# Attention 2 and 3 of a four-layer chain: where the weight splits and key turns stand, and a second buffer for the output weights' parts

## The chip, the cores and the metric

One Trainium2 chip, one of its cores. The metric is the device time of one launch in microseconds. Times "shown" are medians over runs on the chip; durations inside the kernel come from one profiled execution.

## The reference, cut to what matters

A residual stream `x` of 2 batches x 256 tokens x 512 passes four gated attention steps and four gated feed-forward steps. The first step is a quantised product instead of an attention. The three attentions read a context of 2 x 512 x 512:

```
x = x + tanh(g_xattn[2]) * attention2(layernorm(x), ctx, mask)   # 32 heads, 8 key/value heads, dim 128, rotary, 512 keys
x = x + tanh(g_xattn[3]) * attention3(layernorm(x), ctx)         # 16 heads, 4 key/value heads, dim 96, 512 context + 256 own keys

q = heads(x @ wq); k = heads(ctx @ wk); v = heads(ctx @ wv)
p = softmax(q k^T / sqrt(dim) + mask)
out = concat(p v) @ wo
```

Attention 1 is like attention 3, with 8 key/value heads of dim 128 and RMS-normed queries and keys. All is float32. The kernel gets float32 accuracy out of bf16 matmuls: every operand is split into a high and a low bf16 part, and a product is three matmuls (lines 28 to 33: high x high, low x high, high x low).

## The kernel before, in words

The layers run one after the other; a class `Attention` (lines 328 to 1222) makes all three attentions. `norm=True` is attention 1, `rope=True` attention 2; names in the trace begin with `l1x`, `l2x`, `l3x`. Every engine has a loop of its own over the same numbered slots `s` (`tensor` line 635, `scalar` 815, `vector` 986, `gpsimd` 1084, `sync` 1134), and what each does in a slot is written out by hand; semaphores connect them, and nothing else sets the order. Every engine works strictly in the order of its loop.

A **round** is one key/value head with its four query heads, 16 slots; attention 2 has 8 rounds, attention 3 has 4. A half round `H` is one batch, 8 slots. A **unit** `u`, the work of one slot, is the softmax of 128 queries of one head over all keys; four units are a **quad** `q`, whose output is multiplied by v and by the output weights together. Work for a half round begins `LEAD` = 15 slots ahead of its first unit: `half_at(s, offset)` is true in slot 8H - 15 + offset.

The steps of unit `u` in attention 2:
- TensorE makes the scores in slot u (`pe_scores`).
- VectorE takes the max and adds the mask, `l2x_exp <- psum, l2x_mask` (line 918). It waits for GpSimd's low part of unit u-3, since the exponentials have three buffers.
- ScalarE makes the exponential (line 739) in slot u and scales it (line 753) in slot u+1; VectorE's reciprocal (line 941) is between them. ScalarE then rounds it to the high bf16 part, `l2x_probs` (line 747), and GpSimd makes the low part (line 1035) in slot u+2.
- VectorE transposes blocks of it (line 961, `l2x_prob_blocks`) in slot u+3, and SP's queue copies quads of them into `l2x_pT` (line 1132).
- TensorE multiplies with v (lines 580 to 582, from `PV` = 12 slots after the quad's first unit), ScalarE and VectorE split the result into `oT` parts (lines 760 and 967), and TensorE multiplies it with the output weights `wo` (`pe_output`, line 586). VectorE adds to x (line 979).

Beside the units:
- **Projections.** TensorE makes keys and values (per half round two blocks in attention 2, then two blocks of queries). `act_block` copies v high (line 672), `dve_block` makes v low (line 854) and multiplies keys and queries with cosines and sines (lines 858, 870, 886). GpSimd adds the halves (lines 1075 and 1082, `l2x_key_rows`, `l2x_query_rows`). The blocks stand at offsets `block_slots` = (1, 3, 5, 7).
- **Turns.** `turn_slots` gives the offsets at which keys (turn 0) and the two query tiles (turns 1 and 2) are transposed by TensorE (`pe_turn`, line 526), copied as high part by ScalarE (line 728) and as low part by VectorE (line 900).
- **Weight splits.** The weights of a round come by DMA as float32 (`round_weights` for q, k, v in three parts, `l2x_wo_raw` in two). ScalarE makes the high part (lines 780 and 788) and GpSimd the low part (lines 1040 and 1046) of each part. `split_parts` (line 794) says in which slot a part is split; `qkv_splits` and `wo_splits` map a slot's distance to a part, and `act_weights` also issues the DMA that loads the next raw weights.
- `wo_hi` and `wo_lo` are one pair of buffers. A split of round r therefore waits for the products of the round before with them (line 786, `wo_made`). The first part waits for all but two of them, the second part for all.

In a slot of ScalarE the order is: exp(s), scale(s-1), oT high, turns, v or block copies, weight splits, prob high(s-1). In one of VectorE: late adds to x, max(s), transpose(s-3), reciprocal(s-1), oT low, turns' low, blocks. In one of GpSimd: prob low(s-2), key or query halves, then the splits.

By slot of a round (s mod 16), in attention 2: oT is split in slots 1, 5, 9 and 13. The key turn is in slots 2 and 10, the first query turn in 4 and 12, the second in 6 and 14. v is copied in 2, 4, 10 and 12. The qkv splits are in 14, 2 and 3, and the wo splits in 0 and 1 (of the next round's numbering, 16r+16 and 16r+17). TensorE uses the weights of round r from slot 16r+19 on. In attention 3 the wo splits are in slots 16r+16 and 16r+18.

Of the kernel before, what the change touches and what calls it, by code (L numbers as in the profile page):

```python
# [9 lines left out]
BF16 = mybir.dt.bfloat16  # L10
ALU = mybir.AluOpType
ACT = mybir.ActivationFunctionType
AX = mybir.AxisListType

P = 128
D = 512
# [7 lines left out]
GROUP = 4  # L24
# [23 lines left out]
class Core:  # L48
# [25 lines left out]
    def sb(self, name, shape, dt=F32, ctx=None):  # L74
        return (ctx or self.ctx).enter_context(self.nc.sbuf_tensor(name, shape, dt))
# [252 lines left out]
class Attention:  # L328
# [17 lines left out]
    def __init__(self, core, tag, gate, heads, hd, latents, w_qkv, norm=False, rope=False):  # L346
# [12 lines left out]

        self.job_pieces = (2, 2, 4, 2, 2, 2, 4, 2) if latents else (3, 3, 2, 0, 3, 3, 2, 0)  # L360
        self.block_slots = (2, 3, 5, 6, 8) if latents else (1, 3, 5, 7)
        self.turn_slots = (9, 11, 13) if rope else (9, 13)
        self.turn_bank = 3 if rope else 5
        self.pv_pieces = (2, 2, 2, 0) if latents else (2, 2, 0, 0)
        self.pv_last = 2 if latents else 1
        self.heads_of_wo = (7, 7, 8, 8) if rope else (7, 7, 8, 9)
        self.wo_splits = {0: 0, 1: 1} if rope else {0: 0, 2: 1}
        self.qkv_splits = {0: 0, 4: 1, 5: 2} if rope else {0: 0, 3: 1, 5: 2}
        self.SCALED = 0 if rope else self.Q
        self.OPEN = self.Q - (self.TAIL if rope else self.FREE)  # L370
        self.XN = len(self.turn_slots)
# [214 lines left out]
    def pe_output(self, pe, q, h, s):  # L586
        c, HD = self.c, self.HD
# [26 lines left out]
        if h % 2 == 0:  # L614
            self.wait(pe, self.wo_lo, 2 * (q // 4) + h // 2 + 1)
        three(pe, c.bank(self.wo_bank(q, h)), [o[0:HD, h * P:(h + 1) * P] for o in self.oT[q % 2]],
              [w[0:HD, h, :] for w in self.wo], h == 0 or q < self.SCALED,
              h == GROUP - 1 or q < self.SCALED)\
            .then_inc(self.wo_made, 1)

# [161 lines left out]
    def act_split_wo(self, act, r, part):  # L782

        if part == 0:
            self.wait(act, self.wo_loaded, 16 * (r + 1))
        self.wait(act, self.wo_made, 4 * GROUP * r - (2 if part == 0 and r else 0))
        heads = slice(2 * part, 2 * part + 2)
        act.activation(self.wo[0][0:self.HD, heads, :], self.wo_raw[0:self.HD, heads, :], ACT.Copy)\
           .then_inc(self.wo_hi, 1)

    def split_parts(self, s):

        r, at = divmod(s + 18, 16)
        qkv = [(r, self.qkv_splits[at])] if 1 <= r < self.G and at in self.qkv_splits else []
        r, at = divmod(s - self.PV - 4, 16)
        wo = [(r, self.wo_splits[at])] if 0 <= r < self.G and at in self.wo_splits else []
        return qkv, wo

    def act_weights(self, act, s):

        qkv, wo = self.split_parts(s)
        for r, part in qkv:
            self.act_split_qkv(act, r, part)
        for r, part in wo:
            self.act_split_wo(act, r, part)
        r, at = divmod(s + 11, 16)
        if 1 <= r < self.G - 1 and at == 0:
            self.wait(act, self.qkv_lo, 3 * (r + 1))
            self.load_qkv(act, r + 1)
        r, at = divmod(s - self.PV - 8, 16)  # L810
        if 0 <= r < self.G - 1 and at == 0:
            self.wait(act, self.wo_lo, 2 * (r + 1))
            self.load_wo(act, r + 1)
# [228 lines left out]
    def pool_split_wo(self, pool, r, part):  # L1042
        heads = slice(2 * part, 2 * part + 2)
        self.wait(pool, self.wo_hi, 2 * r + part + 1)
        high, low = (w[0:self.HD, heads, :] for w in self.wo)
        pool.tensor_tensor(low, self.wo_raw[0:self.HD, heads, :], high, ALU.subtract).then_inc(self.wo_lo, 1)

    def pool_key_scale(self, pool, H):
# [115 lines left out]
    def run(self, w_o, extra):  # L1164
# [4 lines left out]
        with ExitStack() as st:  # L1169
            sb = lambda name, shape, dt=F32: c.sb(f"{self.tag}_{name}", shape, dt, st)  # L1170
            pair = lambda name, shape: [sb(f"{name}_{p}", shape, BF16) for p in ("hi", "lo")]
            self.wo_raw, self.wo = sb("wo_raw", [P, GROUP, D]), pair("wo", [P, GROUP, D])
            self.kT = [pair(f"kT{b}", [P, self.NK]) for b in range(2)]
            self.qT = [pair(f"qT{b}", [P, GROUP, SQ]) for b in range(2)]
            self.v = [pair(f"v{i}", [P, KB, HD]) for i in range(4)]
# [852 lines left out]
```

## Time and profile before

| | us |
|---|---|
| median of 3 runs | 1742.48 |
| lowest and highest run | 1740.25, 1743.17 |
| the profiled execution | 1740.48 |
| its span in the trace | 1738.7 |
| TensorE busy (share of the span) | 1557.3 (90%) |
| VectorE busy | 1199.9 (69%) |
| ScalarE busy | 1075.7 (62%) |
| GpSimd busy | 1014.5 (58%) |

The trace calls the engines PE (TensorE), DVE (VectorE), ACT (ScalarE), POOL (GpSimd) and SP (SyncE), and PEld is TensorE's weight load. The span is 1.8 us shorter than the execution's own time. Attention 2 lies between about 825 and 1314 us of the span, attention 3 between about 1345 and 1640. An L and a number is a line of the kernel. Lengths on one engine overlap a little with the next instruction, so the distance between two starts is what an instruction takes on its engine.

### The profile page before, as it was taken

The page shows a single profiled execution, that of the slowest core. Times are in us where ns is not written, and L with a number is a line of the kernel's source. Part 1 is how long each engine was busy: PE and PEld are TensorE (multiplying, and loading weights), DVE is VectorE, ACT ScalarE, POOL GpSimd, SP SyncE. Part 2 cuts the span into 40 slices and gives each one's busy share as a digit, 9 for nine tenths or more (in the row PEclk, how much of TensorE's full clock was granted, in tenths as well). Part 3 has the DMA queues.
Part 4 walks back from the last instruction along what each step waited for, and adds up shares of the span by engine and source line. Part 5 has one row for each costly group of instructions (what it writes and reads, how often), then busy time and mean ns, then how long its engine had stood idle before and what let it go on. Part 6 is the DMA issues. An engine that isn't in the chain of part 4 may idle for free. (4 is left out here: it accounts for less than half of the span.)

```text
span 1738.7 us, 27579 instructions
## 1 busy us (share of the span) xinstructions
PE 1557.3 (90%) x9560; PEld 930.5 (54%) x9560; DVE 1199.9 (69%) x2221; ACT 1075.7 (62%) x1922; POOL 1014.5 (58%) x702
## 2 busy tenths in 40 slices
PE   2798999999999999689789999999977889999778
PEld 0375666666666653335555555555423767675333
DVE  7446678787877787773566767676654577779664
ACT  1338878777788774331487877777771376657251
POOL 6627758667677664443466776577642266646261
PEclk9899999999999999899999999999998999999888
DMA  3214456465554455500145543554351156556510
GB/s 121 115 62 102 110 128 147 92 152 139 105 143 98 104 126 113 209 0 21 83 109 134 137 122 89 135 136 95 82 125 66 47 127 148 109 109 130 154 80 25
DMA packets 245610, 188.30 MB, mean 108 GB/s; under 512 B 23728, under 2 KB 237104, under 8 KB 238304
## 3 DMA queue, kind: packets, MB, share of 16 engines
q1 hardware_dynamic: 236624, 146.17, 36.0%
q10 hardware_dynamic: 8848, 40.37, 7.2%
q8 instruction: 77, 1.26, 0.3%
q14 instruction: 61, 0.50, 0.1%
HBM read 76.35 MB, written 1.05 MB: 45 GB/s over the span
## 5 line engine op out<-in xcount | busy, mean ns | idle before, releaser
L1035 POOL TENSOR_TENSOR l1x_probs<-l1x_exp,l1x_probs 128x768 bf16<-128x768 f32 x128 | 233.5, 1828 | 101.5 <-ACT l1x_probs L747 101.3
L1035 POOL TENSOR_TENSOR l2x_probs<-l2x_exp,l2x_probs 128x512 bf16<-128x512 f32 x128 | 163.7, 1282 | 128.4 <-ACT l2x_probs L747 128.4
L739 ACT ACTIVATE l1x_exp<-psum,l1x_exp_bias,l1x_q_scale 128x768 f32<-128x768 f32 x128 | 126.6, 989 | 118.7 <-DVE l1x_exp_bias L926 117.5
L31 PE MATMUL psum<-round_weights_hi,context_T_hi 128*128 128x256 bf16 (+1 forms) x640 | 172.2, 269 | 10.8 <-PEq L1577 6.1
L33 PE MATMUL psum<-round_weights_hi,context_T_lo 128*128 128x256 bf16 (+1 forms) x640 | 172.2, 269 | 0.0
L32 PE MATMUL psum<-round_weights_lo,context_T_hi 128*128 128x256 bf16 (+1 forms) x640 | 172.1, 269 | 0.0
L1040 POOL TENSOR_TENSOR round_weights_lo<-round_weights,round_weights_hi 128x1024 bf16<-128x1024 f32 (+1 forms) x60 | 124.3, 2076 | 70.7 <-ACT round_weights_hi L780 70.7
L1035 POOL TENSOR_TENSOR l3x_probs<-l3x_exp,l3x_probs 128x768 bf16<-128x768 f32 x64 | 116.5, 1824 | 75.5 <-ACT l3x_probs L747 75.5
L739 ACT ACTIVATE l2x_exp<-l2x_exp,l2x_exp_bias 128x512 f32<-128x512 f32 x128 | 91.8, 717 | 96.0 <-DVE l2x_exp_bias L918 94.7
L747 ACT ACTIVATE l1x_probs<-l1x_exp 128x768 bf16<-128x768 f32 x128 | 136.7, 1068 | 1.0
L924 DVE TENSOR_REDUCE l1x_score_max<-psum 128x1 f32<-128x768 f32 x128 | 121.8, 952 | 15.1 <-PE psum L33 14.9
L31 PE MATMUL psum<-round_weights_hi,x_normed_T_hi 128*128 128x256 bf16 (+2 forms) x320 | 101.5, 317 | 28.3 <-POOL round_weights_lo L1040 8.1
L979 DVE SCALAR_TENSOR_TENSOR x_state<-psum,l1x_gate_over_sum,x_state 128x512 f32<-128x512 f32 x128 | 95.2, 744 | 45.2 <-PE psum L33 43.1
L961 DVE STREAM_TRANSPOSE l1x_prob_blocks<-l1x_probs 128x768 f32<-128x768 f32 x128 | 124.1, 970 | 2.1 <-POOL l1x_probs L1035 1.2
L918 DVE CUSTOM_DVE_ANT_0 l2x_exp<-psum,l2x_mask 128x512 f32<-128x512 f32 x128 | 87.3, 682 | 31.3 <-POOL l2x_probs L1035 28.8
L31 PE MATMUL psum<-x_normed_T_hi,round_weights_hi 128*128 128x256 bf16 (+1 forms) x384 | 104.7, 273 | 0.5 <-DVE l3x_v_lo L854 0.5
L33 PE MATMUL psum<-x_normed_T_hi,round_weights_lo 128*128 128x256 bf16 (+1 forms) x384 | 104.6, 272 | 0.0
L32 PE MATMUL psum<-x_normed_T_lo,round_weights_hi 128*128 128x256 bf16 (+1 forms) x384 | 104.6, 272 | 0.0
L32 PE MATMUL psum<-round_weights_lo,x_normed_T_hi 128*128 128x256 bf16 (+2 forms) x320 | 101.4, 317 | 0.0
L33 PE MATMUL psum<-round_weights_hi,x_normed_T_lo 128*128 128x256 bf16 (+2 forms) x320 | 101.2, 316 | 0.0
L739 ACT ACTIVATE l3x_exp<-psum,l3x_exp_bias 128x768 f32<-128x768 f32 x64 | 57.6, 900 | 69.6 <-DVE l3x_exp_bias L929 69.6
L747 ACT ACTIVATE l2x_probs<-l2x_exp 128x512 bf16<-128x512 f32 x128 | 99.0, 773 | 1.2
(375 smaller groups left out, 4787.2 us busy)
## 6 DMA issues: line engine op xcount, KB each, us to landing
l1x_pT<-l1x_prob_blocks SPq DMA_DIRECT2D x504, 96.0 KB, 2.3
l2x_pT<-l2x_prob_blocks SPq DMA_DIRECT2D x504, 64.0 KB, 2.0
l3x_pT<-l3x_prob_blocks SPq DMA_DIRECT2D x248, 96.0 KB, 2.3
round_weights<-l_qkv_dram ACTq DMA_DIRECT2D x12, 1536.0 KB, 6.9
l1x_wo_raw<-l_wo_dram ACTq DMA_DIRECT2D x7, 1024.0 KB, 4.7
l2x_wo_raw<-l_wo_dram ACTq DMA_DIRECT2D x7, 1024.0 KB, 5.5
round_weights<-l_qkv_dram SPq DMA_DIRECT2D x4, 1536.0 KB, 10.2
l3f_w_raw<-l_w_dram SPq DMA_DIRECT2D x6, 1024.0 KB, 13.8
```

The costliest lines, as they stand in the source:

```text
L31: pe.matmul(out, lh, rh, start=first, stop=False)
L32: pe.matmul(out, lh, rl, start=False, stop=False)
L33: return pe.matmul(out, ll, rh, start=False, stop=last)
L739: act.activation(E[:], E[:] if self.rope else c.ps[:, lo:hi], ACT.Exp, bias=self.bias[:, i:i + 1], scale=scale, accum_out=self.sums[:, i:i ...
L747: act.activation(high, self.E[u % 3][:], ACT.Copy).then_inc(self.p_hi, 1)
L918: dve.tensor_tensor_reduce(out=self.E[u % 3][:], in0=c.ps[:, lo:hi], in1=self.mask[:, H % 2 * 2 + t, :], scale=-1.0, scalar=3.0e38, op0=AL ...
L924: dve.reduce_max(top, c.ps[:, lo:hi], AX.X).then_inc(self.max_done, 1)
L961: dve.transpose(out=self.blocks[q % 2][:, :, u % 4, :], in_=self.probs[u % 3][:].rearrange("p (j b) -> p j b", b=32)).then_inc(self.p_bloc ...
L979: dve.scalar_tensor_tensor(c.x[:, t, :], c.bank(self.wo_bank(q, h)), scale, c.x[:, t, :], ALU.mult, ALU.add).then_inc(self.x_done, 1)
L1035: pool.tensor_tensor(low, self.E[u % 3][:], high, ALU.subtract).then_inc(self.p_lo, 1)
L1040: pool.tensor_tensor(low, raw, high, ALU.subtract).then_inc(self.qkv_lo, 1)
```

## The change

- The parts of the output weights have two pairs of buffers in attention 2 and 3, used in turn by round. The second pair lies in the four tiles of normalised rows (`x_normed`), which are used only at an attention's start; each half of them is read as bf16. So ScalarE's wait for the products is for those of two rounds back.
- In these two attentions the wo splits move to slots 16r+10 and 16r+12, and the load of the next raw output weights from slot 16r+20 to 16r+14. Attention 1 keeps one pair and its slots.
- In attention 2 the three splits of the q, k, v weights go from slots 14, 2, 3 (mod 16) to 14, 0, 2.
- In attention 2 the key turn goes from slots 2 and 10 to 1 and 9, and the first query turn from 4 and 12 to 3 and 11. The second query turn stays.

```diff
@@ -359,13 +359,14 @@
 
         self.job_pieces = (2, 2, 4, 2, 2, 2, 4, 2) if latents else (3, 3, 2, 0, 3, 3, 2, 0)
         self.block_slots = (2, 3, 5, 6, 8) if latents else (1, 3, 5, 7)
-        self.turn_slots = (9, 11, 13) if rope else (9, 13)
+        self.turn_slots = (8, 10, 13) if rope else (9, 13)
         self.turn_bank = 3 if rope else 5
         self.pv_pieces = (2, 2, 2, 0) if latents else (2, 2, 0, 0)
         self.pv_last = 2 if latents else 1
         self.heads_of_wo = (7, 7, 8, 8) if rope else (7, 7, 8, 9)
-        self.wo_splits = {0: 0, 1: 1} if rope else {0: 0, 2: 1}
-        self.qkv_splits = {0: 0, 4: 1, 5: 2} if rope else {0: 0, 3: 1, 5: 2}
+        self.wo_splits = {0: 0, 2: 1}
+        self.wo_at = self.PV + 4 if norm else self.PV - 2
+        self.qkv_splits = {0: 0, 2: 1, 4: 2} if rope else {0: 0, 3: 1, 5: 2}
         self.SCALED = 0 if rope else self.Q
         self.OPEN = self.Q - (self.TAIL if rope else self.FREE)
         self.XN = len(self.turn_slots)
@@ -614,7 +615,7 @@
         if h % 2 == 0:
             self.wait(pe, self.wo_lo, 2 * (q // 4) + h // 2 + 1)
         three(pe, c.bank(self.wo_bank(q, h)), [o[0:HD, h * P:(h + 1) * P] for o in self.oT[q % 2]],
-              [w[0:HD, h, :] for w in self.wo], h == 0 or q < self.SCALED,
+              [w[0:HD, h, :] for w in self.wos[q // 4 % 2]], h == 0 or q < self.SCALED,
               h == GROUP - 1 or q < self.SCALED)\
             .then_inc(self.wo_made, 1)
 
@@ -783,16 +784,19 @@
 
         if part == 0:
             self.wait(act, self.wo_loaded, 16 * (r + 1))
-        self.wait(act, self.wo_made, 4 * GROUP * r - (2 if part == 0 and r else 0))
+        if self.norm:
+            self.wait(act, self.wo_made, 4 * GROUP * r - (2 if part == 0 and r else 0))
+        else:
+            self.wait(act, self.wo_made, 4 * GROUP * (r - 1))
         heads = slice(2 * part, 2 * part + 2)
-        act.activation(self.wo[0][0:self.HD, heads, :], self.wo_raw[0:self.HD, heads, :], ACT.Copy)\
+        act.activation(self.wos[r % 2][0][0:self.HD, heads, :], self.wo_raw[0:self.HD, heads, :], ACT.Copy)\
            .then_inc(self.wo_hi, 1)
 
     def split_parts(self, s):
 
         r, at = divmod(s + 18, 16)
         qkv = [(r, self.qkv_splits[at])] if 1 <= r < self.G and at in self.qkv_splits else []
-        r, at = divmod(s - self.PV - 4, 16)
+        r, at = divmod(s - self.wo_at, 16)
         wo = [(r, self.wo_splits[at])] if 0 <= r < self.G and at in self.wo_splits else []
         return qkv, wo
 
@@ -807,7 +811,7 @@
         if 1 <= r < self.G - 1 and at == 0:
             self.wait(act, self.qkv_lo, 3 * (r + 1))
             self.load_qkv(act, r + 1)
-        r, at = divmod(s - self.PV - 8, 16)
+        r, at = divmod(s - self.wo_at - 4, 16)
         if 0 <= r < self.G - 1 and at == 0:
             self.wait(act, self.wo_lo, 2 * (r + 1))
             self.load_wo(act, r + 1)
@@ -1042,7 +1046,7 @@
     def pool_split_wo(self, pool, r, part):
         heads = slice(2 * part, 2 * part + 2)
         self.wait(pool, self.wo_hi, 2 * r + part + 1)
-        high, low = (w[0:self.HD, heads, :] for w in self.wo)
+        high, low = (w[0:self.HD, heads, :] for w in self.wos[r % 2])
         pool.tensor_tensor(low, self.wo_raw[0:self.HD, heads, :], high, ALU.subtract).then_inc(self.wo_lo, 1)
 
     def pool_key_scale(self, pool, H):
@@ -1169,7 +1173,11 @@
         with ExitStack() as st:
             sb = lambda name, shape, dt=F32: c.sb(f"{self.tag}_{name}", shape, dt, st)
             pair = lambda name, shape: [sb(f"{name}_{p}", shape, BF16) for p in ("hi", "lo")]
-            self.wo_raw, self.wo = sb("wo_raw", [P, GROUP, D]), pair("wo", [P, GROUP, D])
+            self.wo_raw = sb("wo_raw", [P, GROUP, D])
+            self.wos = [pair("wo", [P, GROUP, D])] * 2
+            if not self.norm:
+                self.wos[1] = [c.xn[:, 2 * i:2 * i + 2, :].bitcast(BF16).rearrange("p t (m n) -> p (t m) n", n=D)
+                               for i in range(2)]
             self.kT = [pair(f"kT{b}", [P, self.NK]) for b in range(2)]
             self.qT = [pair(f"qT{b}", [P, GROUP, SQ]) for b in range(2)]
             self.v = [pair(f"v{i}", [P, KB, HD]) for i in range(4)]
```

## Rows read from the trace of the kernel before

**Rows 1.** The page, part 1: busy us, share of the span, instructions.

```profile
PE 1557.3 (90%) x9560; PEld 930.5 (54%) x9560; DVE 1199.9 (69%) x2221; ACT 1075.7 (62%) x1922; POOL 1014.5 (58%) x702
```
**Rows 2.** Busy time by stretch: us, five engines, granted clock, DMA share, GB/s.

```profile
970.70:1027.70 57.00, 55.36 (x312) 30.70 (x312) 39.56 (x107) 44.35 (x84) 38.48 (x30) 1.00 0.48 121
...
1450.00:1500.00 50.00, 50.00 (x351) 35.31 (x350) 37.71 (x56) 30.79 (x59) 24.86 (x14) 1.00 0.64 140
...
833.00:837.00 4.00, 3.27 (x8) 1.20 (x9) 0.63 (x2) 0.00 (x0) 0.00 (x0) 0.50 0.34 143
```
**Rows 3.** Waits in 970.7 to 1027.7, attention 2: us in total, times, longest.

```profile
DVE l2x_qT_lo L900 <- ACT l2x_qT_hi L728: 6.0, 4, 2.1
...
DVE l2x_oT_lo L967 <- ACT l2x_oT_hi L760: 5.2, 4, 1.3
...
DVE l2x_kT_lo L900 <- ACT l2x_kT_hi L728: 3.9, 3, 1.3
...
DVE l2x_exp L918 <- POOL l2x_probs L1035: 3.4, 3, 2.0
...
PE psum L31 <- POOL l2x_wo_lo L1046: 0.8, 1, 0.8
```
**Rows 4.** Timeline of VectorE, attention 2: start, us, engine, line, output<-input, [wait].

```profile
1037.35 0.68 DVE L918 CUSTOM_DVE_ANT_0 l2x_exp<-psum,l2x_mask 128x512 f32<-128x512 f32 x1
...
1040.62 0.68 DVE L918 CUSTOM_DVE_ANT_0 l2x_exp<-psum,l2x_mask 128x512 f32<-128x512 f32 x1
...
1052.90 0.68 DVE L918 CUSTOM_DVE_ANT_0 l2x_exp<-psum,l2x_mask 128x512 f32<-128x512 f32 x1
...
1055.57 0.69 DVE L900 TENSOR_TENSOR l2x_kT_lo<-psum,l2x_kT_hi 128x512 bf16<-128x512 f32 x1 [1.31 <-ACT l2x_kT_hi L728]
...
1056.17 0.41 DVE L854 TENSOR_TENSOR l2x_v_lo<-psum,l2x_v_hi 128x256 bf16<-128x256 f32 x1
...
1057.23 0.68 DVE L918 CUSTOM_DVE_ANT_0 l2x_exp<-psum,l2x_mask 128x512 f32<-128x512 f32 x1
...
1058.51 0.67 DVE L918 CUSTOM_DVE_ANT_0 l2x_exp<-psum,l2x_mask 128x512 f32<-128x512 f32 x1
...
1089.34 0.69 DVE L918 CUSTOM_DVE_ANT_0 l2x_exp<-psum,l2x_mask 128x512 f32<-128x512 f32 x1 [1.97 <-POOL l2x_probs L1035]
...
1097.61 0.68 DVE L918 CUSTOM_DVE_ANT_0 l2x_exp<-psum,l2x_mask 128x512 f32<-128x512 f32 x1
```
**Rows 5.** Timeline of ScalarE, same stretch.

```profile
1053.63 0.72 ACT L739 ACTIVATE l2x_exp<-l2x_exp,l2x_exp_bias 128x512 f32<-128x512 f32 x1 [0.70 <-DVE l2x_exp_bias L918]
...
1054.96 0.57 ACT L728 ACTIVATE l2x_kT_hi<-psum 128x512 bf16<-128x512 f32 x1
...
1055.44 0.37 ACT L672 ACTIVATE l2x_v_hi<-psum 128x256 bf16<-128x256 f32 x1
...
1084.27 1.05 ACT L780 ACTIVATE round_weights_hi<-round_weights 128x1024 bf16<-128x1024 f32 x1
```
**Rows 6.** Timeline of GpSimd, same stretch.

```profile
1085.83 2.13 POOL L1040 TENSOR_TENSOR round_weights_lo<-round_weights,round_weights_hi 128x1024 bf16<-128x1024 f32 x1
...
1087.93 1.27 POOL L1035 TENSOR_TENSOR l2x_probs<-l2x_exp,l2x_probs 128x512 bf16<-128x512 f32 x1
```
**Rows 7.** Waits of TensorE in 810 to 1360, attention 2.

```profile
PE psum L31 <- POOL l2x_wo_lo L1046: 13.9, 10, 3.4
```
**Rows 8.** Timeline of TensorE: start of attention 2, its tail, tail of attention 3.

```profile
833.73 0.59 PE L31 MATMUL psum<-round_weights_hi,x_normed_T_hi 128*128 128x512 bf16 x1 [5.52 <-DVE x_normed_T_lo L165]
...
838.31 0.38 PE L33 MATMUL psum<-round_weights_hi,x_normed_T_lo 128*128 128x512 bf16 x1
...
1295.95 0.59 PE L31 MATMUL psum<-l2x_wo_hi,l2x_oT_hi 128*128 128x512 bf16 x1 [3.35 <-POOL l2x_wo_lo L1046]
...
1617.06 0.38 PE L31 MATMUL psum<-l3x_wo_hi,l3x_oT_hi 96*128 96x512 bf16 x1 [1.48 <-POOL l3x_wo_lo L1046]
```
**Rows 9.** Timeline of SP's queue, tail of attention 2.

```profile
1287.65 12.41 SPq L1132 DMA_DIRECT2D l2x_pT<-l2x_prob_blocks  x19
```

## The prediction

> **What bounds the kernel now.** I read the page's first part, then busy time by stretch, then the waits of one round, then the timelines of that round engine by engine, and last the two tails. TensorE is busy for 90% of the span [rows 1], but that is an average over stages. In attention 3's middle it is busy in all 50.00 us of a 50 us stretch [rows 2]: there it is the bound, and a splitting step moved on another engine is worth nothing. Attention 2's middle looks nearly the same, 55.36 of 57.00 us [rows 2], but it is not the same. In a round's waits [rows 3] TensorE waits 0.8 us for the low part of the output weights (and as long for the low part of the next round's weights); VectorE waits 15.1 us for hand-overs from ScalarE (four oT, four qT and three kT) and 3.4 us for GpSimd's low halves of the probabilities; and VectorE never waits for TensorE. So each slot is a loop VectorE, ScalarE, GpSimd, and TensorE's waits are slack: a round lasts 57.0 us (max at 1040.62 and at 1097.61 [rows 4]), while its matmuls need about 55.0 (57.0 less 1.0 for each of the two waits, start to start).
>
> **The ruler.** I count a round from one VectorE max (line 918) to the next, sixteen slots. A bare slot is 1.28 us (1057.23 to 1058.51), one with a hand-over 3.27 (1037.35 to 1040.62) [rows 4]: the hi copy waits for exp and scale. In slot 10 the exp starts 0.73 after the max (1052.90 to 1053.63), the kT hi copy 1.33 later and v_hi 0.48 later again [rows 4, 5]; the lo copy follows its hi by 0.61 (1054.96 to 1055.57), v_lo comes 0.60 after that (1056.17), and the next max 1.06 after v_lo, 4.33 in all. These pieces, walked through the old order, give 57.06.
>
> **Turns moved, slots (9,11,13) to (8,10,13).** A half round is eight slots, and two turns in it change places. (a) Turn 0 joins oT in slots 1 and 9: the hand-over is there already, so one more lo copy, +0.61. (b) v_lo in slots 2 and 10 had been hidden behind kT's hand-over. Alone it waits itself: exp 0.73, then 1.33, v_hi, then v_lo. No row shows v_lo waiting for v_hi. I take the 0.37 us of the copy [rows 5] and the 0.04 us of semaphore that the other hand-over has (0.61 less 0.57), so v_lo starts 2.47 after the max and the slot is 3.53 instead of 4.33, -0.80. Bounds: nothing after the copy, 2.43; as late as the 512-wide copies, 2.67. (c) Turn 1 leaves slots 4 and 12, with v in the same position there, -0.80. (d) It comes into slots 3 and 11, which were bare, +2.00. Sum +1.01 per half, +2.0 per round. The moved turn is earlier for TensorE too; it waits for VectorE's lo half and for rotated rows, and it had a slot's margin on those.
>
> **Splits moved.** Output-weight splits go from slots 0 and 1 to 10 and 12; qkv splits from 14, 2, 3 to 14, 0, 2 (the first of each is in the round before). Same count, same work: ScalarE 0.95 each (a copy of 1.05 [rows 5] whose end the next one overlaps by 0.10) and GpSimd 2.10 each (1085.83 to the next start at 1087.93 [rows 6]). They cost only where GpSimd's split stands ahead of a low half that a max waits for. Now four stand in slots 0, 1, 2 and 3: slot 3 is 2.05 late (the max at 1089.34 waited 1.97 [rows 4]), slot 1 0.23, slot 2 0.22, slot 12 0.80 on ScalarE (the qT waits are 6.0 for 4, where 4 times 1.31 is 5.2 [rows 3]), slot 15 1.39. Together 4.7. In the new order a split in a v slot begins on GpSimd 3.44 after its max and ends at 5.54, and the low half behind it is seen 1.43 later, at 6.97, while the max wants it at 6.81: 0.16 late, twice. Slot 15 keeps 1.36, since the qkv split in slot 14 is not moved. New lateness 1.7, so -3.0 per round.
>
> **Net in attention 2**: +2.0 - 3.0 = -1.0, a round of 56.04. TensorE's 55.0 still fits under it, so the gain is not cut off, but only 1.0 us of slack is left. Five such rounds give -5.1 and the ramp of the first round -0.5: -5.6 at the start of the last round.
>
> **Wait for the wo buffer.** Double buffering drops ScalarE's wait for the products of the round before (line 786); the new one, on products two rounds back, is long met. TensorE's waits on wo_lo, 13.9 us in attention 2 [rows 7], vanish, but most are slack. The load of raw output weights is issued six slots earlier, right behind wo_lo of slot 12; nothing queues behind it but ScalarE's exp, which it delays by its issue, as now. I cost it at nothing.
>
> **Tail of attention 2.** In the last 25 slots the turns and splits of a next round are absent; slots 122 and 124 now hold splits that stood after all the maxima. On GpSimd they cost 3.9 and earlier moves give 3.6 back: +0.3. The pT copies of the last quads go through SP's queue (12.41 us for 19 [rows 9]) and set when the last values begin; they follow the maxima, +0.2. So -5.1 at the end of attention 2. **The clock.** Now TensorE waits 3.35 us at 1295.95 for wo_lo, and goes on at half speed (0.59 us a matmul) [rows 8]. Without it the output of quad 29 is done early, and TensorE then has no work for about 5.4 us before quad 30's values. After an idle of 5.52 at 833.73 [rows 8] the granted clock is 0.50 (1.2 GHz) [rows 2] for 11 matmuls, 4.6 us from start to 838.31. The same here would take 2.1 us from a stretch that now runs at 2.4 GHz. Attention 2: -3.0 with it, -5.1 without. I take it, because the same stage already shows it after 3.35 us. The Trainium skill, page "TensorE: Matmul & The Clock Gate", section "Terms", puts the penalty at throttled time times (1 - K/N), which is half. By that an estimate of the 4.6 us stretch is 2.3, and the rows agree with 2.1.
>
> **Attention 3**: the steady part is TensorE's, 0. At the tail the 1.48 us wait at 1617.06 [rows 8] goes, but the values behind it wait for pT anyway, and the two splits now in slots 58 and 60 delay the transpose of unit 59 by 0.42: +0.4. TensorE's idle there, some 2.5 us, lies where half speed may follow (up to +1.5, not taken). Sum: -3.0 + 0.4 = **-2.6**. The profiled execution is 1740.48 and the median 1742.48; the difference does not touch these stages, so I take -2.6 from the median: **1739.9**. A measurement of this kernel tells about 0.2%, 3.5 us, from no change.
>
> **Rivals.**
> 1. *No half-speed stretch* in attention 2's tail (idle shorter than I count): -5.1 + 0.4 = -4.7, 1737.8. For: the copies might start early enough. Against: the 3.35 us wait already did it. Chance 0.23.
> 2. *Half speed in both tails*: -2.6 + 1.5 = -1.1, 1741.4. Chance 0.14.
> 3. *TensorE is the bound in attention 2*, and each of its waits comes off. Then the 13.9 [rows 7] and 1.5 of attention 3 [rows 8] go: -15.4, 1727.1. For: 90% [rows 1]. Against: VectorE never waits for it [rows 3]. Chance 0.05. The Trainium skill, page "Perfetto Trace Analysis", section "Identifying the Most-Contended Engine", says to optimise the engine of highest occupancy first; by that this change aims right and should be worth this much, and the waits of rows 3 speak against it.
> 4. *Slower: ScalarE in attention 3.* Splits move from slots 16, 18 to 26, 28 (and 42, 44, 58, 60). Slot 26 of ScalarE holds exp, prob, block copies and then a split, which by their durations leaves no idle in it. Late exps stop the scores once they are late by more than TensorE's lead of two slots. If every split passes through, 6 times 0.95 is +5.7, so +3.1, 1745.6; with the clock of rival 2, 1747.1. It decides from 3 of 6 passing through. Against: ScalarE was busy 30.79 of 50 [rows 2]. Chance 0.10.
> 5. *The turns eat the gain*: v_lo comes as late as a 512-wide copy: +0.2 four times a round, +0.8, which is some +5 over the layer with its ramp and tail: +2.4, 1744.9. Chance 0.08.
> The forecast itself has 0.40.
>
> **Range**: it takes in rivals 1 and 2, part of 5 and the lower parts of 4: 1735.5 to 1744.5. Faster by over 0.2% (under 1739.0): rivals 1 and 3 whole, a third of the forecast's spread: 0.42. Slower by over 0.2% (over 1746.0): most of rival 4, a bit of 5: 0.10. The rest 0.48.
>
> **What would show it.** Rounds of attention 2 at 56.0 between maxima (TensorE's window busy about 55 of 56); a hand-over of qT from ScalarE in slots 3 and 11; no 1.97 us wait at slot 4; v_lo with a wait for v_hi of its own; GpSimd's wo splits in slots 10 and 12; the wait for wo_lo gone from TensorE, and one before quad 30's values of 5 us with half speed behind it. A round above 57.0 makes the split term wrong, one above 56.5 with v_lo late makes (b) wrong, and a round near 55 would mean that TensorE had become the bound.

## The result and the profile after

The changed kernel ran at 1728.95 us (median of 4 runs, 1728.65 to 1729.79) where the kernel before had 1741.49 (4 runs, 1740.25 to 1743.17): a ratio of 0.9928 (95% interval 0.9911 to 0.9945), 12.5 us less. That lies below the forecast range. Two later comparisons of the same two kernels gave 0.9949 (0.9925 to 0.9972) and 0.9953 (0.9934 to 0.9973), some 8 to 9 us. All 18 runs of the changed kernel lie between 1722.38 and 1734.33 (median 1728.3). In later comparisons the kernel before ran anywhere from 1729.57 to 1743.83, with medians from 1736.4 to 1737.6, and 1740.05 in the 12 runs of its own repetition. The three runs shown ahead of the prediction (1740.25 to 1743.17) all lay in the upper part of that.

The changed kernel's page, first part (busy us, share, instructions), answers to [rows 1]; its span is 1727.3:

```profile
PE 1556.0 (90%) x9560; PEld 931.7 (54%) x9560; DVE 1202.1 (70%) x2221; ACT 1076.8 (62%) x1922; POOL 1014.7 (59%) x702
```

Busy times hardly differ. One round of attention 2, from max to max, as busy time by stretch (columns as in [rows 2]):

```profile
955.85:1011.85 56.00, 56.00 (x319) 31.27 (x317) 39.70 (x107) 44.40 (x84) 38.56 (x30) 1.00 0.49 123
```

A round is 56.0 us where it was 57.0, as forecast (56.04). TensorE is busy in all 56.00 us of it, where the forecast had about 55; the ends of matmuls are modelled in the profile, and the kernel with qkv splits in 13, 2 and 3, further down, does the same matmuls in 54.7 a round, so this does not make TensorE the bound. The waits of VectorE in that round answer to [rows 3] (us in total, times, longest):

```profile
DVE l2x_oT_lo L971 <- ACT l2x_oT_hi L761: 5.2, 4, 1.3
DVE l2x_qT_lo L904 <- ACT l2x_qT_hi L729: 5.2, 4, 1.3
...
DVE l2x_v_lo L858 <- ACT l2x_v_hi L673: 4.4, 4, 1.1
...
DVE l2x_exp L922 <- POOL l2x_probs L1039: 2.6, 2, 1.3
```

The wait for kT is gone, since its low copy stands behind oT's; v_lo waits for v_hi 1.1 us four times, which is new; the max's 2.6 holds the wait of slot 15 twice, once at each end of the window. TensorE's two waits are gone. VectorE's timeline, slots 1 to 3 (the turns' new places):

```profile
959.05 0.68 DVE L922 CUSTOM_DVE_ANT_0 l2x_exp<-psum,l2x_mask 128x512 f32<-128x512 f32 x1
...
961.71 0.69 DVE L971 TENSOR_TENSOR l2x_oT_lo<-psum,l2x_oT_hi 128x512 bf16<-128x512 f32 x1 [1.31 <-ACT l2x_oT_hi L761]
962.32 0.68 DVE L904 TENSOR_TENSOR l2x_kT_lo<-psum,l2x_kT_hi 128x512 bf16<-128x512 f32 x1
962.91 0.68 DVE L922 CUSTOM_DVE_ANT_0 l2x_exp<-psum,l2x_mask 128x512 f32<-128x512 f32 x1
...
965.37 0.42 DVE L858 TENSOR_TENSOR l2x_v_lo<-psum,l2x_v_hi 128x256 bf16<-128x256 f32 x1 [1.10 <-ACT l2x_v_hi L673]
966.43 0.68 DVE L922 CUSTOM_DVE_ANT_0 l2x_exp<-psum,l2x_mask 128x512 f32<-128x512 f32 x1
...
969.10 0.69 DVE L904 TENSOR_TENSOR l2x_qT_lo<-psum,l2x_qT_hi 128x512 bf16<-128x512 f32 x1 [1.31 <-ACT l2x_qT_hi L729]
969.88 0.69 DVE L922 CUSTOM_DVE_ANT_0 l2x_exp<-psum,l2x_mask 128x512 f32<-128x512 f32 x1
```

v_lo starts 2.46 us after its max (forecast 2.47), the three slots last 3.86, 3.52 and 3.45 (forecast 3.89, 3.53, 3.44). The 1.97 us wait at slot 4 [rows 4] is gone.

### The profile page after: what moved, and what is told of

It is laid out like the page before. It is cut to its first block and busy times, and to the rows that moved or that the text cites. A ratio compares the mean times of both kernels' runs of the same rounds, so it can differ in the third digit from the quotient of the medians.

```text
span 1727.3 us, 27577 instructions
## 1 busy us (share of the span) xinstructions
PE 1556.0 (90%) x9560; PEld 931.7 (54%) x9560; DVE 1202.1 (70%) x2221; ACT 1076.8 (62%) x1922; POOL 1014.7 (59%) x702
## 5 line engine op out<-in xcount | busy, mean ns | idle before, releaser
L740 ACT ACTIVATE l3x_exp<-psum,l3x_exp_bias 128x768 f32<-128x768 f32 x64 | 57.6, 899 | 67.4 <-DVE l3x_exp_bias L933 67.4
```

The source lines that it names most:

```text
L740: act.activation(E[:], E[:] if self.rope else c.ps[:, lo:hi], ACT.Exp, bias=self.bias[:, i:i + 1], scale=scale, accum_out=self.sums[:, i:i ...
```

## Where the 12.5 us of the first comparison lay

I cut each profile where a stage of TensorE begins. "Attention 2" runs from its first product with normalised rows to attention 3's first product; "end of attention 3" from VectorE's 49th max there to the next layer's first turn.

| stage, us | before | after |
|---|---|---|
| to attention 1's first product with normalised rows | 107.3 | 108.3 |
| from there to attention 2's | 726.5 | 721.0 |
| attention 2 | 518.5 | 514.6 |
| attention 3 up to its 49th max | 211.6 | 211.6 |
| end of attention 3 | 79.5 | 78.9 |
| the rest of the span | 95.4 | 93.0 |

4.4 of the 11.4 us between the two spans lie ahead of attention 2 and 2.4 in the last layer, together 6.8, where not an instruction was changed. The first experiment takes up that part.

## The experiments

Every kernel's ratio is to runs of the kernel before in the same comparison; the stages come from each one's own profile. In eight of the 20 profiles the record of attention 2's first matmul is missing, and the stage is counted from the second, 0.4 us later.

| kernel | median us | ratio (95%) | round, att. 2 | att. 2 | end of att. 3 |
|---|---|---|---|---|---|
| before again | 1740.05 | 1.0009 (0.9994 to 1.0024) | 57.0 | 518.4 | 83.9 |
| attention 2's part alone | 1732.75 | 0.9978 (0.9961 to 0.9994) | 56.0 | 515.1 | 79.5 |
| attention 3's part alone | 1734.22 | 0.9985 (0.9967 to 1.0002) | 57.0 | 518.1 | 78.9 |
| turns back | 1741.93 | 1.0026 (1.0015 to 1.0038) | 57.6 | 527.5 | 78.9 |
| changed kernel again | 1727.91 | 0.9949 (0.9925 to 0.9972) | 56.0 | 515.1 | 78.9 |
| turns alone | 1736.56 | 0.9998 (0.9981 to 1.0015) | 56.4 | 517.6 | 81.1 |
| wo splits alone | 1742.91 | 1.0032 (1.0019 to 1.0044) | 57.4 | 524.9 | 79.5 |
| qkv splits in 13, 2, 3 | 1721.19 | 0.9909 (0.9884 to 0.9934) | 54.7 | 508.2 | 79.0 |
| pair of buffers alone | 1736.63 | 0.9994 (0.9978 to 1.0010) | 57.0 | 518.6 | 79.5 |
| changed kernel, third | 1726.62 | 0.9953 (0.9934 to 0.9973) | 56.0 | 513.7 | 78.9 |
| also turn 2 at 12 | 1723.07 | 0.9918 (0.9901 to 0.9936) | 55.0 | 507.7 | 78.8 |
| also last wo splits early | 1720.12 | 0.9908 (0.9892 to 0.9925) | 54.7 | 504.8 | 78.8 |
| pair in attention 2 | 1737.61 | 0.9998 (0.9985 to 1.0011) | 57.0 | 518.3 | 85.3 |
| pair in attention 3 | 1736.41 | 1.0000 (0.9989 to 1.0010) | 57.0 | 518.9 | 85.3 |
| 13, 2, 3 with attention 3 as before | 1725.22 | 0.9926 (0.9914 to 0.9939) | 54.7 | 508.2 | 79.4 |
| load late in attention 3 | 1734.29 | 0.9981 (0.9969 to 0.9994) | 56.0 | 515.0 | 82.8 |
| load late in attention 2 | 1731.50 | 0.9969 (0.9955 to 0.9983) | 56.0 to 58.5 | 520.6 | 78.8 |
| qkv splits alone | 1748.57 (one run) | before 1741.09 (one run) | 59.1 | 531.9 | 83.9 |

**Before again** (no edit).

> The kernel before, unchanged, for a second profile and a spread. In the first pair of profiles 4.4 us of the gain lie ahead of attention 2 and 2.5 behind attention 3, in stages whose code is the same, as half-speed stretches of TensorE of other lengths. Theory A (chance in the clock, other in each execution): the first matmul of attention 2 stands somewhere in 829 to 834 us in this profile, and the runs spread over some 4 us. Theory B (the order of the program decides): it stands at 833.7 within 0.3, and the runs stay at 1740 to 1743, ratio 1.000 within 0.001.

Theory A, and more of it than it said. The first product of attention 2 stands at 828.07 us, not at 833.73, and the runs go from 1729.57 to 1743.59, over 14 us instead of some 4. Three stretches in unchanged code, each from the same instruction to the same instruction, in the first profile of the kernel before and then in the second (busy time by stretch, columns as in [rows 2]; the granted clock is the third number from the end):

```profile
174.27:183.87 9.60, 9.12 (x49) 5.21 (x50) 4.93 (x10) 5.64 (x9) 3.77 (x3) 0.82 0.17 35
632.31:642.21 9.90, 9.90 (x41) 4.43 (x39) 7.95 (x14) 6.17 (x10) 6.79 (x4) 0.77 0.56 157
710.72:720.05 9.33, 8.64 (x14) 3.56 (x15) 2.12 (x2) 6.23 (x7) 1.06 (x1) 0.75 0.96 407
```

```profile
174.67:182.64 7.97, 7.44 (x48) 4.78 (x50) 4.93 (x9) 5.63 (x9) 3.81 (x3) 1.00 0.22 45
631.07:638.71 7.64, 7.55 (x40) 3.56 (x38) 7.57 (x13) 5.91 (x10) 6.83 (x4) 1.00 0.74 204
707.20:714.23 7.03, 6.34 (x14) 2.65 (x15) 2.12 (x2) 6.22 (x7) 1.06 (x1) 1.00 1.03 435
```

The same instructions run partly at half speed in one execution and at full speed in the other. The three stretches are 1.6, 2.3 and 2.3 us shorter, 6.2 together, and the whole stage from attention 1 to attention 2 is 6.2 shorter (726.5 to 720.3). Over all 20 profiles this stage takes 719.7 to 726.8 us, in the same code. So the first comparison overstated the gain.

**One attention at a time.** The part of the other attention is undone: turns, splits, load, pair and wait.

> The change in attention 2 alone; attention 3 keeps its one pair of buffers and its slots. By the rounds in the trace attention 2 itself is 3.9 us shorter and attention 3 gave 0.7. Theory A (gains add up stage by stage): about 3.9 under before plus whatever the clock does elsewhere, ratio 0.9978, so 1737.6. Theory B (the unchanged stages are faster because of the changed program): attention 2 starts at about 829.4 and the time is about 1730, ratio 0.993.

> The change in attention 3 alone (second pair of buffers in the tile of normalised rows, splits at 16r+10 and 16r+12). Attention 2 as before, rounds of 57.0. Theory A: within 1 us of before, ratio 0.9996. Theory B: if the time of unchanged stages hangs on the program's layout, 1730 to 1742 are all possible, and the first matmul of attention 2 moves from 833.7. A third, that attention 3's tail sets off a cheaper stretch in the last layer (its wait for l3f_w_lo was 3.4 and is 2.0): 1.5 to 3 us under before, all of it after 1600 us.

Attention 2 alone is as theory A has it, 0.22% (3.8 us). Attention 3 alone has 0.15% (2.6 us), more than theory A's 1 us and as much as the third theory's 1.5 to 3; but its interval reaches just past no change, so the runs do not decide between these two. Together the parts make 6.4 us.

**The changed kernel again, twice.**

> The changed kernel unchanged, for a second profile and many runs. The kernel before spread from 1730.0 to 1743.5 in 35 runs, with a median of 1737.3, so the 12.5 us of the first comparison may be partly the luck of four runs. Theory A (stages add up): the gain is the 3.7 to 4.4 us of attention 2, ratio 0.9977, with single runs spread over 10 us. Theory B (the first comparison tells the size): ratio 0.9928 within 0.001, all runs under 1731.

> The changed kernel once more, for its ratio on another chip allotment. So far 0.9928 from 4 runs and 0.9949 (0.9925 to 0.9972) from 7. Stages that the change touches add up to 4 to 6 us by the profiles: attention 2 3.1 to 3.9, attention 3's tail 0.5, or 2.1 where its last products run at half speed before. By that the ratio is 0.9965 to 0.9977; if it is again under 0.9955, something beyond these stages hangs on the change.

Neither theory as put: single runs spread over 12 us, as A says, but the gain is 8 to 9 us, between the two. The third comparison (0.9953) is just under the 0.9955 that was to mean something beyond the counted stages. The last experiments go after the rest.

**The turns back.**

```diff
-        self.turn_slots = (8, 10, 13) if rope else (9, 13)
+        self.turn_slots = (9, 11, 13) if rope else (9, 13)
```

> The changed kernel with the key and query turns of attention 2 back at offsets 9, 11 and 13. By the sum the turns cost 2.0 us a round and the splits bring 3.0, so without the moved turns a round should be about 54.0 by VectorE's loop; TensorE needs about 55.0 and then bounds it: rounds of 55.0, attention 2 another 5 to 6 us shorter, ratio to before about 0.990. Rival (the moved splits bring their gain only together with the moved turns, since a split in a slot that holds turn and v copies makes GpSimd and ScalarE late): rounds of 56.5 or more, slower than the changed kernel by 3 us or more.

The rival. The prediction priced the turns at +2.0 us a round and the splits at -3.0. Here the splits alone, without the turns, cost +0.6. VectorE's maxima of slots 11 and 12:

```profile
1113.43 0.68 DVE L922 CUSTOM_DVE_ANT_0 l2x_exp<-psum,l2x_mask 128x512 f32<-128x512 f32 x1
1116.56 0.69 DVE L922 CUSTOM_DVE_ANT_0 l2x_exp<-psum,l2x_mask 128x512 f32<-128x512 f32 x1 [1.77 <-POOL l2x_probs L1039]
```

Slot 11 has nothing of its own on VectorE, but a split stands on GpSimd in slot 10, so the next max waits 1.77 us, and the slot takes 3.13. With the turn in this slot VectorE is busy handing over (3.44) while GpSimd catches up. I redid the walk of the prediction for each placement whole, engine by engine, instead of pricing edits one by one. It gives 57.05 for before, 56.00 for the change and 57.59 for this kernel (measured 57.0, 56.0, 57.6); these three were known when I made it. The next runs test it on rounds that were not.

**Single parts of attention 2, on the kernel before.** Turns alone; pair and wo splits alone (16r+10, 16r+12, with the load at 16r+14); qkv splits alone (14, 0, 2).

> The kernel before with the key turn and first query turn of attention 2 moved (8, 10, 13), nothing else. The prediction's addition prices the turns at +2.0 us a round: rounds of 59.0, attention 2 some 12 us longer. The slot-by-slot walk with the durations of the rows, after the turns-back run showed that the parts do not add, gives 56.5: the bare slot 3 behind the pile of splits now holds a hand-over, so GpSimd has time to catch up, and the lateness of slots 3 and 12 goes. Then attention 2 is 3 us shorter than before, ratio 0.998.

> The kernel before with the second pair of wo buffers and the wo splits at 16r+10 and 16r+12 in attention 2 alone; turns and qkv splits stay. By the prediction's addition the splits' move is the gain: a round of about 55 us or less (TensorE's bound 55.0). By the walk: slots 10 and 12 hold turn, v and now a split, GpSimd comes late to slots 11 and 13, slot 11 grows from 1.28 to 3.1, slot 3 keeps its lateness from the two qkv splits: a round of 57.4, 2 us longer over the layer, ratio 1.001.

> The kernel before with the two later qkv splits of attention 2 in slots 0 and 2 instead of 2 and 3; turns, output-weight splits and buffers as before. By the prediction's addition splits cost only by their pile, and this loosens it: 57.0 or less. By the walk it puts a qkv split ahead of the wo split in slot 0, with another in slot 1 and 2: GpSimd falls further behind in slots 1 to 3, and a round takes 59.2 us, slot 1 alone 5.6 instead of 3.5, attention 2 some 10 us longer.

Measured rounds are 56.4, 57.4 and 59.1, the walk's 56.5, 57.4 and 59.2; the addition's 59.0, 55 and 57 are all off by 2 us or more. The walk says nothing of the stage's end, and the whole times came out worse than expected. The turns alone shorten the round, but the time from the last max to attention 3's first product is 2.0 us longer there (66.2 against 64.2), and the ratio is 0.9998 instead of 0.998. The wo splits alone have 1.0032 instead of 1.001, with 67.0 us behind the last max. With the qkv splits alone, GpSimd and then VectorE in slots 0 to 2:

```profile
1019.05 2.14 POOL L1040 TENSOR_TENSOR round_weights_lo<-round_weights,round_weights_hi 128x1024 bf16<-128x1024 f32 x1 [0.85 <-ACT round_weights_hi L780]
1021.15 2.13 POOL L1046 TENSOR_TENSOR l2x_wo_lo<-l2x_wo_raw,l2x_wo_hi 128x1024 bf16<-128x1024 f32 x1
1023.25 1.27 POOL L1035 TENSOR_TENSOR l2x_probs<-l2x_exp,l2x_probs 128x512 bf16<-128x512 f32 x1
```

```profile
1019.06 0.68 DVE L918 CUSTOM_DVE_ANT_0 l2x_exp<-psum,l2x_mask 128x512 f32<-128x512 f32 x1
...
1024.66 0.69 DVE L918 CUSTOM_DVE_ANT_0 l2x_exp<-psum,l2x_mask 128x512 f32<-128x512 f32 x1 [1.60 <-POOL l2x_probs L1035]
```

Two splits ahead of one low half: slot 1 takes 5.60 us. Each split is harmless or dear by what the slots around it hold.

**The pair of buffers alone**: old slots, second pair, weaker wait.

> The kernel before with the second pair of wo buffers in attention 2 and 3 and the weaker wait, every split and turn in its old slot. If the wait for the buffer cost anything, the low parts in slots 0 and 1 would now be ready sooner and TensorE's waits for them shorter. By the walk ScalarE never waited for it: rounds of 57.0 as before, attention 2's stage 517 to 518.5 us (from its first product with the normalised rows to attention 3's first product), ratio 1.000 within 0.002. A gain of 2 us or more would say that the buffer itself was worth something.

Rounds of 57.0, ratio 0.9994: the buffer brings nothing by itself. It is what lets the splits stand ahead of the last products with the old weights.

**Three steps further.** Qkv splits in slots 13, 2, 3 (the base of the slot count is shifted by one); then turn 2 at offset 12; or, instead of that, the last round's wo splits early.

```diff
-        self.qkv_splits = {0: 0, 2: 1, 4: 2} if rope else {0: 0, 3: 1, 5: 2}
+        self.qkv_splits = {-1: 0, 4: 1, 5: 2} if rope else {0: 0, 3: 1, 5: 2}
```

> The changed kernel with attention 2's qkv splits in slots 13, 2 and 3 instead of 14, 0 and 2. By the walk slot 15 loses the 1.36 us for which its max waits for GpSimd's low half behind the split of slot 14: VectorE's loop falls from 56.0 to 54.8 a round, and TensorE, which needs 55.0, becomes the bound. Rounds of 55.0 to 55.2, attention 2 some 5 us shorter than in the changed kernel, ratio to before 0.995. Rival: TensorE's share of the coupling (it has no slack left and waits for turns or for the low part of the query weights) eats it: 56 or more.

> The qkv splits in 13, 2, 3 and the second query turn at offset 12 (slots 5 and 13, beside oT) instead of 13. By the walk VectorE's loop falls from 54.8 to 53.7 a round. In the round of 54.7 TensorE was busy in every one of 54.72 us. If it is the bound there, the round stays at 54.7 and the time is that of the kernel with 13, 2, 3 within 2 us, with TensorE named as what VectorE waits for; if not, rounds of 53.7 to 54.2 and 3 to 5 us less.

> The kernel with qkv splits in 13, 2, 3 and the last round's two wo splits of attention 2 in slots 114 and 116 instead of 122 and 124. In the changed kernel slots 123 and 125 take 5.2 and 4.8 us since GpSimd's splits stand ahead of low halves that the maxima wait for. If the maxima set the end of attention 2, its last ones come 3 to 5 us earlier and the stage is 3 us shorter; if SP's queue, which copies quad after quad of probabilities, sets it, the maxima move and the stage does not, within 1 us.

The first has rounds of 54.7 where the walk has 54.8 and I had put TensorE at 55.0, attention 2 in 508.2 and ratio 0.9909. With turn 2 moved the walk has 53.7, but the round comes to 55.0, and for the first time the max waits for TensorE (waits in one round, then busy time by stretch):

```profile
DVE l2x_exp L923 <- PE psum L33: 1.6, 3, 0.9
DVE l2x_exp L923 <- POOL l2x_probs L1040: 1.2, 1, 1.2
```

```profile
1011.82:1066.83 55.01, 54.67 (x308) 30.85 (x313) 39.85 (x108) 44.50 (x84) 38.47 (x30) 1.00 0.50 125
```

So TensorE's bound is near 54.7 to 55.0, and the change stopped 1.0 to 1.3 us short of it. The third did as neither theory says: from the first max to the last it is only 0.6 us shorter, but the stage 3.4, and 2.5 of that lie behind the last max (63.9 us instead of 66.3). Its ratio, 0.9908, is not told from the first's; these two are the fastest kernels here.

**The rest of the gain.** The last layer had taken 91.7 to 93.1 us wherever attention 3 had the second pair, and 93.2 to 95.4 elsewhere.

> The kernel before with the second pair of wo buffers in attention 2 only, old slots. So far the last layer (from its first turn of normalised rows to the span's end) took 91.7 to 93.0 us in seven profiles of kernels with the pair in attention 3, and 93.2 to 95.4 in five without. If the pair in attention 3 does it, the last layer takes 93.2 or more here; if it is chance in the half-speed stretches, it may as well be 92. Time: ratio 1.000 within 0.0015 either way.

> The kernel before with the second pair in attention 3 only, old slots. If the pair does it, the last layer takes 91.7 to 93.0 us and the ratio to before is about 0.999; if it is chance, 93.2 or more is as likely, ratio 1.000.

> Attention 2 as in the kernel with qkv splits in 13, 2 and 3; attention 3 as before (one pair, old slots). That kernel with the changed attention 3 had 0.9909. If attention 3's part of the change is worth 0.5 to 2 us at its own tail and nothing after, the ratio is 0.991 to 0.992 and the last layer takes anything from 91.7 to 95; if the pair in attention 3 also shortens the last layer, the last layer takes 93.2 or more and the ratio is 0.9925 or more.

With the pair in attention 3 the last layer takes 93.2, with it in attention 2 93.3: the pair by itself does not do it. The third kernel has 93.9 and a ratio of 0.9926, against 91.8 and 0.9909 with the changed attention 3, as its second branch put it: so something in attention 3's part does reach the last layer. And the first two had an end of attention 3 of 85.3 us instead of 79.5, which led to the next question. In ten profiles with attention 3's old slots it takes 79.4 to 79.5 five times and 81.1 to 85.3 five times (mean 81.7); in nine with the new ones 78.8 to 79.0 every time. The kernel before, VectorE and TensorE:

```profile
1586.01 0.98 DVE L961 STREAM_TRANSPOSE l3x_prob_blocks<-l3x_probs 128x768 f32<-128x768 f32 x1 [1.83 <-DMA l3x_pT<-l3x_prob_blocks]
```

```profile
1588.07 0.39 PE L31 MATMUL psum<-l3x_kT_hi,l3x_qT_hi 96*128 96x512 bf16 x1 [1.22 <-DVE l3x_kT_lo L900]
```

The transpose waits for a copy of probabilities, the keys' low part stands behind it, TensorE behind that, in four of the ten profiles long enough (2.9 us) that it goes on at half speed. The load of raw output weights was issued 7 us before. Two kernels put this load alone back to 16r+20, in attention 3 (the edit below) or in attention 2 (the same with the two attentions exchanged).

```diff
-        r, at = divmod(s - self.wo_at - 4, 16)
+        r, at = divmod(s - self.wo_at - (4 if self.norm or self.rope else 10), 16)
```

> The changed kernel with attention 3's load of the next raw output weights issued six slots later, at 16r+20 as before; splits and buffers stay. In the kernel before this load (768 KB, issued at 1579.05) shares the DMA engines with the copies of the probabilities; VectorE's transpose at 1586.01 waits 1.83 us for such a copy, TensorE 1.22 (2.9 in two other profiles) for the low part of the keys behind it, and in four of nine profiles with old slots the last round and what follows it takes 81 to 85 us instead of 79.5; in all eight with the new slots it takes 78.8 to 78.9. If the load is the cause: the wait for the copy and the one for the keys' low part are back, and the stretch from the 49th maximum to the next layer takes 79.4 or more, in this profile or on the mean of runs 0.6 to 3 us. If the splits' places are: 78.8 as in the changed kernel and no such waits.

> The changed kernel with attention 2's load of the next raw output weights at 16r+20 as before. If the load's place matters in attention 2 too, rounds grow over 56.0 or the last rounds' copies come later; in steady rounds the copies have 14 us a quad and need some 10, so I expect rounds of 56.0 and a stage within 1 us of the changed kernel's 514.3 to 515.1.

In attention 3 both waits are back:

```profile
1575.22 0.98 DVE L965 STREAM_TRANSPOSE l3x_prob_blocks<-l3x_probs 128x768 f32<-128x768 f32 x1 [2.06 <-DMA l3x_pT<-l3x_prob_blocks]
```

```profile
1578.77 0.39 PE L31 MATMUL psum<-l3x_kT_hi,l3x_qT_hi 96*128 96x512 bf16 x1 [2.76 <-DVE l3x_kT_lo L904]
```

The end of attention 3 is 82.8 and the ratio goes from about 0.995 to 0.9981. The opposite, the kernel before with only this load early, was not run. The last layer takes 94.2, and the last layers sort by this load better than by the pair: 91.7 to 93.1 us in the nine profiles with attention 3's load early (mean 92.3), 92.5 to 95.4 in the eleven with it late (mean 93.6). That would be 1.3 us for the load's place or for the splits that moved with it. Only the 94.2 comes from the load alone, and how a load would reach so far no run shows.

In attention 2 I expected nothing and was wrong: three of its rounds grow, to 56.3, 57.2 and 58.5 (from 55.7, 56.0 and 56.0), with slot 7 up to 3.46 instead of 1.28. VectorE behind that slot's max:

```profile
1153.99 0.71 DVE L965 STREAM_TRANSPOSE l2x_prob_blocks<-l2x_probs 128x512 f32<-128x512 f32 x1 [2.10 <-DMA l2x_pT<-l2x_prob_blocks]
```

The two loads are issued at 1140.62 and 1144.88, so 2.5 MB share the DMA engines with the copies, which land in 2.9 us instead of 2.0. The stage takes 520.6. Late alone is not enough for this: in all five rounds that have both loads they are issued 4.3 us apart, and only three grow; and in the kernel before they are issued 5.0 us apart in every such round, the copies there land in 2.0 us, and slot 7 stays at 1.28.

## Why the prediction was wrong

- **The round of attention 2**: right in sum, -1.0 us, and the slots agree to 0.03. The attribution to edits was wrong. "Turns +2.0" was priced from a bare slot 3, but slot 3 already lasted 3.3 since GpSimd was late in it, so a hand-over there costs nothing; I had booked that lateness as the splits' gain. The two errors cancelled, since both were made against the same old order and the sum was taken over the whole new one. Of the four partial combinations run here, the same prices missed each by 2 us or more.
- **The tail and the clock**: forecast one idle of 5.4 us before quad 30's values and 2.1 us lost to half speed; the first profile has two idles on TensorE and half speed behind each, 0.62 granted in the second's stretch:

```profile
1282.82 0.38 PE L31 MATMUL psum<-x_normed,l2x_oT_hi 128*128 128x512 bf16 x1 [3.29 <-issue]
...
1290.54 0.42 PE L581 MATMUL psum<-l2x_pT,l2x_v_hi 128*128 128x512 bf16 x1 [3.53 <-DMA l2x_pT<-l2x_prob_blocks]
```

```profile
1290.50:1295.00 4.50, 4.46 (x13) 1.69 (x14) 0.00 (x0) 0.00 (x0) 0.00 (x0) 0.62 0.63 146
```

The second profile of the same kernel has it nearer to the forecast, one long idle before these values and 0.59 granted over the 5.3 us that follow:

```profile
1288.66 0.61 PE L581 MATMUL psum<-l2x_pT,l2x_v_hi 128*128 128x512 bf16 x1 [4.94 <-DMA l2x_pT<-l2x_prob_blocks]
```

From the max of slot 102 to attention 3 the changed kernel takes 2.0 us more (forecast +2.6). Attention 2 in all: -3.8 (means 518.5 of six profiles with attention 2 as before, 514.7 of five with it changed), forecast -3.0.
- **The load: "I cost it at nothing"** is the step of the mechanism that failed. In attention 3 its new place takes off the wait of the transposes and all that hangs on it. Put back alone, it costs 3.9 us there (82.8 for 78.9, one profile). The end of attention 3 as a whole gains 0.6 us in the luckier half of the profiles and up to 6.4 in the others, 2.8 on the mean (81.7 less 78.9). I had +0.4 there. In attention 2 putting it back costs 0.16% (0.9969 against the 0.9953 of the third comparison; the intervals overlap). That is not a gain over the kernel before, whose loads made nothing wait there: it is a loss that the other moves would have brought without this one.
- **The wo wait**: nothing, as forecast (0.9994). **Rival 3** (TensorE the bound in attention 2, -15.4) fell, though 1727.1 is near what was measured: its mechanism would show in the round, and TensorE takes over only near 55. The prediction took from the Trainium skill, page "Perfetto Trace Analysis", section "Identifying the Most-Contended Engine", that the engine of highest occupancy comes first, and so TensorE's 90%. The same section judges TensorE's headroom not by the share of its matmuls but by FLOPs and by the share of weight loads, which is 54% here [rows 1], so the 15.4 us do not follow from it; and the rounds of 54.7 with the same matmuls show that TensorE was not the bound. **Rival 2** (half speed at attention 3's tail too) came in one of the changed kernel's three profiles: behind an idle of 1.90 us at 1601.60 the granted clock is 0.50 for 2 us, while in the second profile it stays at 1.00 behind one of 1.97. It cost nothing, as the end of attention 3 is 78.9 in all three. **Rival 4** (attention 3's ScalarE) did not come, as attention 3 up to its 49th max takes 211.6 us before and after, nor did **rival 5** (v_lo starts 2.46 us behind its max, not 2.67).
- **The base and the range** are the larger part of the miss. I took three runs within 2.9 us as the kernel's spread, added only the change's own doubts, and put all code outside the two attentions at no difference. The kernel spreads over 14 us. In the first pair of profiles the forecast -2.6 and the measured -11.4 us part like this: attention 2 -3.9 for -3.0, the end of attention 3 -0.6 for +0.4, and -6.8 for nothing in code that was not changed. The two profiles of the kernel before differ there by 7.9, of which 6.2 are the half-speed stretches shown above. By the later comparisons the change is worth 8 to 9 us, so with the prediction's own base, the high median of 1742.48, the time would still have come out at about 1734, below the range.

Attention 2's 3.8, attention 3's 2.8 and the last layer's 1.3 make 7.9 us; the comparisons with most runs have 8.2 to 8.9, with intervals of 3.5 to 4 us to either side. The first two terms are means over profiles that differ in the edits of that attention; the third is only a sorting of 20 profiles, and its cause stays open.

## What to carry to other kernels

Where engines pass work round a loop, walk the whole new order slot by slot and take the difference of the sums; prices of single edits do not add, since a stall in one slot hides a cost put into it. A DMA that moves is an edit with a price: look at what copies run beside its old and its new place, and at who waits for them. And take the spread of a kernel from more than three runs before saying how sure a gain of under one per cent is.

## What the runs showed of the hardware

- The same program runs the same instructions of TensorE at full or at half speed from one execution to the next. One stretch at 631 us took 7.64 us at a granted clock of 1.00 and 9.90 at a mean of 0.77. Such stretches made 6.2 us between two profiles of the kernel before; its runs spread over 14 us, and no profile shows how much of that is the clock.
- After an idle of 1.1 to 1.3 us on TensorE at one place of attention 3 its speed stayed as it was. After 2.8 to 2.9 us at the same place, in five profiles, it fell to half speed about 1 us later or at once (granted 0.50 to 0.67 over the 4 us that follow). At another place 1.90 us was followed by half speed in one profile and 1.97 us by full speed in another.
- A 1.0 MB load and a 1.5 MB load issued 4.3 us apart came with 64 KB copies landing in 2.9 us instead of 2.0 in one round, enough to stop VectorE for 2.1 us. At the same distance two of five rounds showed no such wait, and 5.0 us apart none did.
